# ScalarE evicts three of the four mixed PSUM banks in some rounds of a mixture of experts, VectorE one

## The chip, the cores and the metric

The kernel runs on one core of one Trainium2 chip. The metric is the device time of the whole program in microseconds (us), here the median of several runs. PE is TensorE, ACT is ScalarE, DVE is VectorE, POOL is GpSimd, SP is SyncE (it issues the DMAs); PEld is TensorE's weight load.

## The reference, cut to what matters

The program is one layer of a perceiver: cross attention, a state space model, and a feed-forward block whose experts are merged per token position. Only the last block bears on this change. For each of T = 64 positions it mixes the weights of E = 8 experts with gate values `g`, and then applies the mixed weights to the 32 rows of the batch at that position:

```
g  = gate.mean(axis=1)
W1 = einsum('be,eoi->boi', g, eW1)
b1 = g @ eb1
W2 = einsum('be,eoi->boi', g, eW2)
b2 = g @ eb2
y  = relu(einsum('bsi,boi->bso', x, W1) + b1[:, None, :])
y  = einsum('bsi,boi->bso', y, W2) + b2[:, None, :]
```

Here the index `b` of the gate counts the 64 positions; the inner size is 1024, the outer 256. The result is added to `x`.

## The kernel before, in words

`experts` (from L1710) is the last stage, some 300 of the 2534 us. The inner size is cut into FT = 8 blocks `ob` of 128. Each block has two *halves*, counted by `half = 2 * ob + second`, so there are 16 halves, and one more at the end that mixes nothing. In a half with `second == 0` TensorE mixes the first weights of block `ob` (two stages `st` of 128 columns, into the tiles W1), and beside that it applies the *second* weights W2 of the block before, `ob - 1`; in a half with `second == 1` it mixes the second weights of block `ob` into W2, and applies the first weights of the same block. The title's "some rounds" are those of the halves 2, 4, ..., 14: first weights are mixed, second weights are applied.

A half is eight *rounds* k = 0 to 7, all written out by hand on each engine; round number n = 4 * st + v counts them over the stage (0 to 127). In a round:

- `mix` on TensorE (matmuls at L1837) makes 32 products of 32x128 float16, which fill four PSUM banks: banks 0 and 1 are pair 0, banks 2 and 3 are pair 1. The last product of a pair increments `mixed[pair]`. There is one set of these four banks only, so round n + 1 may not write a pair before round n has been read out of it: L1845 waits for `kept_even` (pair 0), L1849 for `kept_odd` (pair 1). In odd rounds four of the products, all of pair 0 (`early`), are issued between the two waits; in even rounds both waits come first.
- The two pairs are read out into the float32 tiles W1 or W2 (128x1024 each): ScalarE takes pair v % 2 (`keep_mixed`, L1941), VectorE the other one (`keep_mixed`, L1973). They change sides from round to round.
- Behind `mix` on TensorE's queue stands the work of applying. In the halves of the change that is `apply2` (matmuls L1900, 16 of 128x256 float32 a round; for block 0 also the two bias products L1896), which fills one more bank, `u_done`; VectorE then adds that bank to X (`add`, L1980, behind its eviction of the same round). In the other halves it is `apply1` (L1866, L1871), whose banks ScalarE evicts (`keep_pre`, L1948), TensorE transposes (`turn`, L1879) and ScalarE evicts again with a Relu (`keep_turned`, L1952). The last such transposition and eviction of a block fall into round 0 of the half of the change.

Ahead of this, SP loads the natural weights (L1749) and has them transposed by DMA (L188), and POOL cuts them into high and low halves (L177, L181); SP waits for both `mixed` semaphores before it overwrites the rows of an older stage. Each engine's queue runs in the order written.

Of the kernel before, what the change touches and what calls it, by code (L numbers as in the profile page):

```python
# [18 lines left out]
ACT = mybir.ActivationFunctionType  # L19
AX_X = mybir.AxisListType.X  # L20

P = 128
B, T, C = 32, 64, 256
# [17 lines left out]
FT = DFF // P  # L41
# [1668 lines left out]
def experts(nc, a, out, sem, tensor_in, psum, X, ident, nhalf, xT, room):  # L1710
    NQ = T // 4
    with ExitStack() as ctx:
        sb = tensor_in(ctx)
        W1 = [sb(f"W1_{k}", [P, T, P]) for k in range(2)]
        W2 = sb("W2", [P, T, C])
        wnat = [sb(f"wnat{n}", [P, E, P]) for n in range(2)]
        cols = [room.cols, sb("wcol", [P, 16 * P], F16)[:, :]]
# [59 lines left out]
        def mix_psum(n):  # L1777
            return psum[:, 1024 * (n % 2):1024 * (n % 2) + 1024]
# [1 line left out]
        def apply_bank(n):  # L1780
            return bank(psum, 4 + n % 4)

        def mixed_out(st, u):
            s, cols = st % 4, slice(16 * u, 16 * u + 16)
            if s < 2:
                return W1[s][:, :, cols].rearrange("p t (g a) -> p t g a", a=2)
            return W2[:, :, (s - 2) * P + 16 * u:(s - 2) * P + 16 * u + 16].rearrange("p t (g a) -> p t g a", a=2)

        def mixed_in(n):
            return mix_psum(n).rearrange("p (g t a) -> p t g a", g=8, a=2)  # L1790

        @block.sync
        def _(sp):
# [29 lines left out]
        @block.tensor  # L1823
        def _(pe):
            def mix(st, v):
                n = 4 * st + v
                if n == 0:
                    pe.wait_ge(g_step, 7)
                    pe.wait_ge(eb_done, 1)
                if v == 0:  # L1830
                    pe.wait_ge(room.rows_in[st % 3], 64 * (st // 3) + 64)

                def step(i, pair):
                    h, g = divmod(i, 2)
                    for q in (2 * pair, 2 * pair + 1):
                        r = slice(32 * q, 32 * q + 32)
                        ins = pe.matmul(bank(psum, q)[:, P * h:P * h + P], tiles[st % 3][h][r, v, :],  # L1837
                                        Gbd[g][r, :, :].rearrange("p t a -> p (t a)"), start=(g == 0), stop=(g == 1))
                    if i == 7:
                        ins.then_inc(mixed[pair], 1)  # L1840


                early = 2 * (n % 2)
                if n:
                    pe.wait_ge(kept_even, n)  # L1845
                for i in range(early):
                    step(i, 0)
                if n:
                    pe.wait_ge(kept_odd, n)  # L1849
                for i in range(8):  # L1850
                    if i + early < 8:
                        step(i + early, 0)
                    step(i, 1)

            def apply1(ob, q):
                G, r = divmod(q, 4)
                if ob == q == 0:
                    pe.wait_ge(g_rows, 3)
                    pe.wait_ge(eb_done, 5)
                if q == 0:  # L1860
                    pe.wait_ge(kept_even, 16 * ob + 8)
                    pe.wait_ge(kept_odd, 16 * ob + 8)
                if r == 0 and ob:
                    pe.wait_ge(added, 8 * (ob - 1) + 4 + G + 1)
                ps = apply_bank(G)[:, r * P:(r + 1) * P]
                pe.matmul(ps, Gexp[0:96, 4 * q:4 * q + 4, :].rearrange("p t b -> p (t b)"), eb1s[0:96, ob * P:(ob + 1) * P],  # L1866
                          start=True, stop=False)
                for k in range(2):
                    for j in range(4):
                        t = 4 * q + j  # L1870
                        ins = pe.matmul(ps[32 * j:32 * j + 32, :], xT[:, k, t * B:(t + 1) * B], W1[k][:, t, :],  # L1871
                                        start=False, stop=(k == 1))
                if r == 3:
                    ins.then_inc(h_done, 1)

            def turn(ob, G):
                pe.wait_ge(hpre_kept, 4 * ob + G + 1)
                for r in range(4):
                    ins = pe.transpose(apply_bank(G)[:, r * P:(r + 1) * P], hpre[G % 2][:, r * P:(r + 1) * P], ident[:, :])  # L1879
                ins.then_inc(h_turned, 1)  # L1880

            def apply2(ob, q):
                Q, r = divmod(q, 2)
                if q == 0:
                    pe.wait_ge(kept_even, 16 * ob + 16)
                    pe.wait_ge(kept_odd, 16 * ob + 16)
                if q % 4 == 0:
                    pe.wait_ge(h_kept, 4 * ob + q // 4 + 1)
                if r == 0:
                    if Q < 4:  # L1890
                        pe.wait_ge(h_kept, 4 * ob + Q + 1)
                    else:
                        pe.wait_ge(added, 8 * ob + Q - 4 + 1)
                ps = apply_bank(4 + Q)[:, r * C:(r + 1) * C]
                if ob == 0:
                    pe.matmul(ps, Gexp[0:96, 4 * q:4 * q + 4, :].rearrange("p t b -> p (t b)"), eb2s[0:96, :],  # L1896
                              start=True, stop=False)
                for j in range(4):
                    t = 4 * q + j
                    ins = pe.matmul(ps[32 * j:32 * j + 32, :], hT[:, t * B:(t + 1) * B], W2[:, t, :],  # L1900
                                    start=(ob > 0), stop=True)
                if r == 1:
                    ins.then_inc(u_done, 1)

            def keep_clock(n):

                for _ in range(2 * n):
                    pe.matmul(apply_bank(2)[:, 0:2 * P], ident[:, :].bitcast(F16)[:, 0:P], ident[:, :].bitcast(F16), start=True, stop=True)  # L1908

            pe.wait_ge(wide, 2)  # L1910
            for m in range(2):
                ins = pe.matmul(psum[:, 1024:1024 + T], gW2w[:, m, :], hs[:, m, :], start=(m == 0), stop=(m == 1))
            ins.then_inc(g_mm, 1)

            for half in range(2 * FT + 1):
                ob, second = divmod(half, 2)
                for k in range(8):
                    if half < 2 * FT:
                        st, v = 2 * half + k // 4, k % 4
                        mix(st, v)  # L1920
                    if half == 0:
                        keep_clock(3 if k % 2 == 0 else 5)

                    if second:
                        for q in QUADS[k]:
                            apply1(ob, q)
                        if k in (2, 4, 6):
                            turn(ob, k // 2 - 1)
                    elif ob:
                        if k == 0:  # L1930
                            turn(ob - 1, 3)
                        for q in QUADS[k]:
                            apply2(ob - 1, q)

        @block.scalar
        def _(act):
            def keep_mixed(st, v):

                pair = v % 2
                act.wait_ge(mixed[pair], 4 * st + v + 1)  # L1940
                act.activation(mixed_out(st, 2 * v + pair), mixed_in(pair), ACT.Copy)\  # L1941
                   .then_inc(kept_odd if pair else kept_even, 1)

            def keep_pre(ob, G):
                act.wait_ge(h_done, 4 * ob + G + 1)
                if 4 * ob + G >= 2:
                    act.wait_ge(h_turned, 4 * ob + G - 1)
                act.activation(hpre[G % 2], apply_bank(G), ACT.Copy).then_inc(hpre_kept, 1)  # L1948

            def keep_turned(ob, G):  # L1950
                act.wait_ge(h_turned, 4 * ob + G + 1)
                act.activation(hT[:, 512 * G:512 * G + 512], apply_bank(G), ACT.Relu).then_inc(h_kept, 1)  # L1952

            for half in range(2 * FT + 1):
                ob, second = divmod(half, 2)
                for k in range(8):
                    if half < 2 * FT:
                        st, v = 2 * half + k // 4, k % 4
                        keep_mixed(st, v)
                    if second:  # L1960
                        if k in (2, 4, 6):
                            keep_turned(ob, k // 2 - 1)
                        if k % 2:
                            keep_pre(ob, k // 2)
                    elif ob and k == 0:
                        keep_turned(ob - 1, 3)

        @block.vector
        def _(dve):
            def keep_mixed(st, v):  # L1970
                pair = 1 - v % 2
                dve.wait_ge(mixed[pair], 4 * st + v + 1)
                dve.tensor_copy(mixed_out(st, 2 * v + pair), mixed_in(pair)).then_inc(kept_odd if pair else kept_even, 1)  # L1973

            def add(ob, Q):
                dve.wait_ge(u_done, 8 * ob + Q + 1)
# [109 lines left out]
```

## Time and profile before

| | |
|---|---|
| median of three runs | 2535.37 us (2529.61, 2535.37, 2535.54) |
| span of the profiled execution, first to last instruction | 2534.2 us |
| mean granted clock of TensorE in it | 0.991 |
| busy over the span: PE, DVE, ACT, POOL | 95%, 68%, 47%, 71% |
| the experts' rounds (halves 0 to 15) in the trace | 2235.0 to 2520 us |

Of the profiled execution the span is what is given, and no time of its own beside it; the span is 1.2 us under the median of the runs, which are not the same execution. A sum made on the trace is therefore made against 2534.2 us and 1.2 us is added. Times in rows are microseconds from the start of the span, "mean ns" excepted.

### The profile page before, as it was taken

The page shows a single profiled execution, that of the slowest core. Times are in us where ns is not written, and L with a number is a line of the kernel's source. Part 1 is how long each engine was busy: PE and PEld are TensorE (multiplying, and loading weights), DVE is VectorE, ACT ScalarE, POOL GpSimd, SP SyncE. Part 2 cuts the span into 40 slices and gives each one's busy share as a digit, 9 for nine tenths or more (in the row PEclk, how much of TensorE's full clock was granted, in tenths as well). Part 3 has the DMA queues.
Part 4 walks back from the last instruction along what each step waited for, and adds up shares of the span by engine and source line. Part 5 has one row for each costly group of instructions (what it writes and reads, how often), then busy time and mean ns, then how long its engine had stood idle before and what let it go on. Part 6 is the DMA issues. An engine that isn't in the chain of part 4 may idle for free. (4 is left out here: it accounts for less than half of the span.)

```text
span 2534.2 us, 60898 instructions
## 1 busy us (share of the span) xinstructions
PE 2404.7 (95%) x24196; PEld 1492.7 (59%) x24196; DVE 1734.8 (68%) x3179; ACT 1191.2 (47%) x2482; POOL 1800.9 (71%) x1395
## 2 busy tenths in 40 slices
PE   5999999999999999999999999999999788889998
PEld 3666666666666666666666666666653222355555
DVE  5666666666666666666666666666656899866775
ACT  3344443444434444444444443443335688645564
POOL 4878887878777787878788787878740499755441
PEclk8999999999999999999999999999999899999999
DMA  7899999999899998989998999989973300068773
GB/s 201 173 189 188 187 188 184 186 180 194 176 187 183 189 187 188 187 172 196 181 193 185 184 184 188 184 183 187 193 139 87 71 1 1 1 107 135 129 124 80
DMA packets 1153020, 397.44 MB, mean 157 GB/s; under 512 B 1071264, under 2 KB 1123120, under 8 KB 1152608
## 3 DMA queue, kind: packets, MB, share of 16 engines
q1 hardware_dynamic: 1152736, 393.55, 79.1%
q8 instruction: 191, 3.13, 0.5%
q14 instruction: 93, 0.76, 0.1%
HBM read 124.97 MB, written 4.19 MB: 51 GB/s over the span
## 5 line engine op out<-in xcount | busy, mean ns | idle before, releaser
L606 PE MATMUL psum<-yN,hT 128*128 128x384 f16 x3072 | 776.0, 327 | 12.0 <-DMA lT<-xT 8.5
L607 PE MATMUL psum<-yN,lT 128*128 128x192 f16 x3072 | 754.2, 246 | 0.0
L590 PE MATMUL psum<-yT,Q 128*128 128x512 f16 (+2 forms) x4096 | 744.9, 334 | 0.0
L590 PEld LDWEIGHTS psum<-yT,Q 128*128 128x128 f16 x4096 | 377.3, 97 | 374.3 <-issue 87.6
L896 DVE TENSOR_REDUCE mx<-psum 128x1 f32<-128x801 f32 (+1 forms) x512 | 500.0, 987 | 80.4 <-PE psum L590 71.1
L546 POOL TENSOR_TENSOR pl<-prob,ph 128x1601 f16<-128x1601 f32 x128 | 414.2, 3236 | 180.3 <-DVE ph L905 151.6
L546 POOL TENSOR_TENSOR xT<-xT 128x1601 f16<-128x1601 f32 x128 | 413.5, 3230 | 158.0 <-DVE xT L905 113.1
L769 ACT ACTIVATE xT<-psum,nb 128x1601 f32<-128x1601 f32 x128 | 204.5, 1597 | 500.6 <-DVE nb L898 494.9
L769 ACT ACTIVATE prob<-psum,nb 128x1601 f32<-128x1601 f32 x128 | 204.4, 1597 | 496.0 <-DVE nb L898 496.0
L606 PEld LDWEIGHTS psum<-yN,hT 128*128 128x128 f16 x3072 | 300.9, 98 | 204.6 <-issue 15.7
L905 DVE CAST xT<-xT 128x1601 f16<-128x1601 f32 x128 | 156.3, 1221 | 223.1 <-ACT xT L769 223.1
L607 PEld LDWEIGHTS psum<-yN,lT 128*128 128x128 f16 x3072 | 301.1, 98 | 6.3
L905 DVE CAST ph<-prob 128x1601 f16<-128x1601 f32 x128 | 148.7, 1162 | 224.4 <-ACT prob L769 224.4
L1973 DVE COPY W<-psum 128x1024 f32<-128x1024 f32 x128 | 156.6, 1223 | 80.8 <-PE psum L1837 80.2
L1555 ACT ACTIVATE h<-hs,dec 128x512 f32<-128x512 f32 x252 | 163.6, 714 | 26.3 <-POOL hs L1609 26.1
L1609 POOL TENSOR_SCALAR hs<-h 128x512 f32<-128x512 f32 x256 | 154.4, 616 | 28.9 <-DVE h L1509 12.0
L1512 DVE SCALAR_TENSOR_TENSOR h<-psum,Bb,h 128x512 f32<-128x512 f32 x252 | 169.9, 742 | 2.3 <-ACT h L1555 1.1
L1941 ACT ACTIVATE W<-psum 128x1024 f32<-128x1024 f32 x128 | 131.2, 1025 | 85.2 <-PE psum L1837 84.4
L513 POOL TENSOR_TENSOR yN<-stage,yN 128x768 f16<-128x768 f32 x96 | 157.9, 1644 | 7.7
L585 PE MATMUL psum<-yT,Q 64*128 64x512 f16 (+2 forms) x1024 | 131.9, 336 | 10.3 <-POOL yT L505 6.2
L915 DVE SCALAR_TENSOR_TENSOR psum<-psum,rden,Olo 128x192 f32<-128x192 f32 x256 | 108.9, 425 | 39.9 <-ACT Olo L787 12.9
L787 ACT ACTIVATE Olo<-psum,rden 128x192 f32<-128x192 f32 x256 | 107.3, 419 | 15.2 <-PE psum L610 15.1
(211 smaller groups left out, 3361.2 us busy)
## 6 DMA issues: line engine op xcount, KB each, us to landing
stage<-in_ctxN SPq DMA_DIRECT2D x96, 384.0 KB
wnat<-in_WF SPq DMA_DIRECT2D x31, 512.0 KB, 5.0
stage<-in_ctxT SPq DMA_DIRECT2D x32, 400.5 KB
stage<-in_ctxT SPq DMA_DIRECT2D x64, 200.2 KB
stage<-in_ctxT SPq DMA_DIRECT2D x32, 400.0 KB
stage<-in_ctxT SPq DMA_DIRECT2D x64, 200.0 KB
OT<-Oh SPq DMA_TRANSPOSE x256, 2.9
stage<-in_ctxR SPq DMA_DIRECT2D x64, 48.8 KB
```

The costliest lines, as they stand in the source:

```text
L513: pool.tensor_tensor(N_[:, m:m + 4, CTX:], v, N_[:, m:m + 4, 0:CTX], ALU.subtract).then_inc(piece_cut, 1)
L546: pool.tensor_tensor(pl[G % 2][:, 0:J], prob[G % 2], ph[G % 2][:, 0:J], ALU.subtract).then_inc(lo_kept, 1)
L590: ins = pe.matmul(psS[:, lo:hi], Q[p % 2][:, q, b, tt * P:(tt + 1) * P], yT[b][:, y, lo:hi], start=False, stop=(n == 3))
L606: pe.matmul(psO[:, 0:2 * CTX], hT[G % 2][:, n, :], yN[b][:, n, :], start=(n == 0), stop=False)
L607: pe.matmul(psO[:, 0:CTX], lT[G % 2][:, n, :], yN[b][:, n, 0:CTX], start=False, stop=False)
L769: act.activation(prob[G % 2], psS, ACT.Exp, bias=nb[:, G % 2:G % 2 + 1], scale=SCALE, accum_out=den[:, G % 4:G % 4 + 1]).then_inc(expd, 1)
L896: dve.tensor_reduce(mx[:, m + n:m + n + 1], psS[:, lo:hi], AX_X, ALU.max).then_inc(maxed, 1)
L905: dve.tensor_copy(ph[G % 2][:, 0:J], prob[G % 2]).then_inc(hi_kept, 1)
L1512: dve.scalar_tensor_tensor(h2[g][:, :], psU[g], Bb[:, g, t:t + 1], h1[g][:, :], ALU.mult, ALU.add).then_inc(h2_done, 1)
L1555: act.activation(h1[g][:, :], hs[g][(t + 1) % 2][:, :], ACT.Copy, scale=dec[:, g, t:t + 1]).then_inc(h1_done, 1)
L1609: pool.tensor_scalar(hs[g][t % 2][:, :], h2[g][:, :], 100.0, -100.0, ALU.min, ALU.max).then_inc(clipped, 1)
L1973: dve.tensor_copy(mixed_out(st, 2 * v + pair), mixed_in(pair)).then_inc(kept_odd if pair else kept_even, 1)
```

## The change

In rounds 8 to 127 whose half is even (`shared`: the halves 2, 4, ..., 14, so 56 rounds), ScalarE first evicts its own pair as before and then also the second bank (`LOWER`) of the other pair; VectorE evicts the first bank (`UPPER`) of that pair alone. A pair that is read out by two engines counts two increments for that round, and TensorE's waits ask for the new sums (`kept_by`). Nothing else is changed: the same products, the same banks, the same tiles.

```diff
-        def mixed_out(st, u):
-            s, cols = st % 4, slice(16 * u, 16 * u + 16)
+        def mixed_out(st, u, part=slice(0, 8)):
+            s, cols = st % 4, slice(16 * u + 2 * part.start, 16 * u + 2 * part.stop)
...
+        UPPER, LOWER = slice(0, 4), slice(4, 8)
+
+        def shared(n):
+            return n // 8 % 2 == 0 and 8 <= n < 16 * FT
+
+        def kept_by(pair, n):
+
+            return sum(2 if shared(m) and pair == 1 - m % 2 else 1 for m in range(n))
...
                 if n:
-                    pe.wait_ge(kept_even, n)
+                    pe.wait_ge(kept_even, kept_by(0, n))
                 for i in range(early):
                     step(i, 0)
                 if n:
-                    pe.wait_ge(kept_odd, n)
+                    pe.wait_ge(kept_odd, kept_by(1, n))
...
                 act.activation(mixed_out(st, 2 * v + pair), mixed_in(pair), ACT.Copy)\
                    .then_inc(kept_odd if pair else kept_even, 1)
+                if shared(4 * st + v):
+                    other = 1 - pair
+                    act.wait_ge(mixed[other], 4 * st + v + 1)
+                    act.activation(mixed_out(st, 2 * v + other, LOWER), mixed_in(other, LOWER), ACT.Copy)\
+                       .then_inc(kept_odd if other else kept_even, 1)
...
-                dve.tensor_copy(mixed_out(st, 2 * v + pair), mixed_in(pair)).then_inc(kept_odd if pair else kept_even, 1)
+                part = UPPER if shared(4 * st + v) else slice(0, 8)
+                dve.tensor_copy(mixed_out(st, 2 * v + pair, part), mixed_in(pair, part))\
+                   .then_inc(kept_odd if pair else kept_even, 1)
```

(`apply1` and `apply2` wait for `kept_by(0, ...)` and `kept_by(1, ...)` at their first product of a half, in place of the plain counts.)

## Rows read from the trace of the kernel before

**Rows 1.** The page, its first part: busy time of each engine.
```profile
PE 2404.7 (95%) x24196; PEld 1492.7 (59%) x24196; DVE 1734.8 (68%) x3179; ACT 1191.2 (47%) x2482; POOL 1800.9 (71%) x1395
```

**Rows 2.** Windows, rounds 1 to 7: us, busy PE, PEld, DVE, ACT, POOL, clock, DMA.
```profile
2279.95:2295.27 15.32, 15.09 (x351) 6.84 (x350) 12.77 (x15) 7.17 (x8) 8.19 (x16) 1.00 0.83 139
2316.14:2329.61 13.47, 12.06 (x337) 6.44 (x329) 12.79 (x15) 7.17 (x7) 8.21 (x16) 1.00 0.72 112
...
2489.14:2502.61 13.47, 12.06 (x337) 6.44 (x329) 12.79 (x15) 7.17 (x7) 0.46 (x1) 1.00 0.38 61
```

**Rows 3.** The chain that ended last, in half 8.
```profile
2386.73 0.68 PE psum L1837 x32
...
2387.47 1.11 issue
2388.58 0.68 DVE X L1980
...
2389.27 1.24 DVE W L1973
...
2390.59 0.68 PE psum L1837 x32
```

**Rows 4.** Timeline of half 8, rounds 0 to 3, in order of start.
```profile
2383.01 1.02 ACT L1941 ACTIVATE W<-psum 128x1024 f32<-128x1024 f32 x1
...
2383.93 0.59 ACT L1952 ACTIVATE Q<-psum 128x512 f32<-128x512 f32 x1
...
2384.72 0.64 PE L1837 MATMUL psum<-Gbd,wrow 32*128 32x128 f16 x32
...
2385.45 1.02 ACT L1941 ACTIVATE W<-psum 128x1024 f32<-128x1024 f32 x1 [0.94 <-PE psum L1837]
2385.46 1.21 DVE L1973 COPY W<-psum 128x1024 f32<-128x1024 f32 x1
...
2387.39 1.02 ACT L1941 ACTIVATE W<-psum 128x1024 f32<-128x1024 f32 x1 [0.92 <-PE psum L1837]
2387.44 1.23 DVE L1973 COPY W<-psum 128x1024 f32<-128x1024 f32 x1 [0.16 <-PE psum L1837]
...
2388.47 0.87 PE L1837 MATMUL psum<-Gbd,wrow 32*128 32x128 f16 x32
...
2389.28 1.07 PE L1900 MATMUL psum<-W,Q 128*32 128x256 f32 x16
2389.39 1.02 ACT L1941 ACTIVATE W<-psum 128x1024 f32<-128x1024 f32 x1 [0.97 <-PE psum L1837]
```

**Rows 5.** Timeline at the end of half 8: rounds 7, and 0 of half 9.
```profile
2396.94 1.22 DVE L1973 COPY W<-psum 128x1024 f32<-128x1024 f32 x1
...
2398.93 1.03 ACT L1941 ACTIVATE W<-psum 128x1024 f32<-128x1024 f32 x1 [0.84 <-PE psum L1837]
```

**Rows 6.** Groups of lines in half 8 (2383 to 2398.9).
```profile
L1973 DVE COPY W<-psum 128x1024 f32<-128x1024 f32 x8 | 9.8, 1223 | 1.4 <-PE psum L1837 1.4
...
L1980 DVE TENSOR_TENSOR X<-psum,X 128x512 f32<-128x512 f32 x8 | 5.5, 686 | 0.6 <-PE psum L1900 0.6
...
L1948 ACT ACTIVATE hpre<-psum 128x512 f32<-128x512 f32 x1 | 0.6, 598 | 0.4 <-PE psum L1871 0.4
```

**Rows 7.** The DMA queue's waits, from 2277 us on (us in total, times, longest).
```profile
SPq L187 <- PE psum L1837: 36.1, 18, 3.4
```

**Rows 8.** Windows in half 0 (columns as in rows 2).
```profile
2238.70:2243.40 4.70, 3.41 (x80) 2.42 (x80) 4.57 (x5) 2.05 (x2) 4.70 (x6) 1.00 0.14 28
...
2248.00:2252.00 4.00, 3.97 (x73) 2.75 (x74) 1.95 (x3) 1.48 (x2) 0.90 (x3) 0.50 1.31 197
```

**Rows 9.** Timeline of TensorE in half 0.
```profile
2242.22 1.26 PE L1908 MATMUL psum<-ident 128*128 128x256 f16 x10
2248.03 1.04 PE L1837 MATMUL psum<-Gbd,wrow 32*128 32x128 f16 x32 [4.55 <-DMA wrow<-wcol]
...
2251.41 2.31 PE L1908 MATMUL psum<-ident 128*128 128x256 f16 x10
```

More of the change, by code:

```diff
@@ L1781, in apply_bank, with mixed_in @@
             return bank(psum, 4 + n % 4)
-        def mixed_out(st, u):
-            s, cols = st % 4, slice(16 * u, 16 * u + 16)
+        def mixed_out(st, u, part=slice(0, 8)):
+            s, cols = st % 4, slice(16 * u + 2 * part.start, 16 * u + 2 * part.stop)
             if s < 2:
                 return W1[s][:, :, cols].rearrange("p t (g a) -> p t g a", a=2)
-            return W2[:, :, (s - 2) * P + 16 * u:(s - 2) * P + 16 * u + 16].rearrange("p t (g a) -> p t g a", a=2)
-        def mixed_in(n):
-            return mix_psum(n).rearrange("p (g t a) -> p t g a", g=8, a=2)
+            lo = (s - 2) * P
+            return W2[:, :, lo + cols.start:lo + cols.stop].rearrange("p t (g a) -> p t g a", a=2)
+        def mixed_in(n, part=slice(0, 8)):
+            return mix_psum(n)[:, P * part.start:P * part.stop].rearrange("p (g t a) -> p t g a", t=T, a=2)
+        UPPER, LOWER = slice(0, 4), slice(4, 8)
[3 more added lines that the diff above has]
+            return sum(2 if shared(m) and pair == 1 - m % 2 else 1 for m in range(n))
         @block.sync
@@ L1860, in apply1 @@
                 if q == 0:
-                    pe.wait_ge(kept_even, 16 * ob + 8)
-                    pe.wait_ge(kept_odd, 16 * ob + 8)
+                    pe.wait_ge(kept_even, kept_by(0, 16 * ob + 8))
+                    pe.wait_ge(kept_odd, kept_by(1, 16 * ob + 8))
                 if r == 0 and ob:
@@ L1884, in apply2 @@
                 if q == 0:
-                    pe.wait_ge(kept_even, 16 * ob + 16)
-                    pe.wait_ge(kept_odd, 16 * ob + 16)
+                    pe.wait_ge(kept_even, kept_by(0, 16 * ob + 16))
+                    pe.wait_ge(kept_odd, kept_by(1, 16 * ob + 16))
                 if q % 4 == 0:
```

## The prediction

> **What bounds the kernel now.** I read the page first: TensorE is busy 95% of the span [rows 1], but that is an average over stages, so the question is what ends each round in the seven halves that the change touches. Windows laid from ScalarE's eviction of round 1 to that of the next half's round 0 hold seven round steps each [rows 2]. Six of the seven halves (4 to 14) take 13.47 or 13.48 us, that is 1.924 us a round; in them VectorE is busy 12.79 us, 95% of the time, TensorE 12.06 us (1.72 us a round, 0.20 idle) and ScalarE 7.17 us, about half. Half 2 is different: 15.32 us with TensorE busy 15.09, because of its bias products; TensorE is its bound. So in six halves VectorE sets the pace. The chain of waits says the same [rows 3]: a mix, then VectorE's addition and its copy without a break between them, then the next mix. The mix and the rest of TensorE's round lie beside the addition. VectorE's round is 1.22 us for the copy and 0.69 us for the addition [rows 6], 1.91 us.
>
> The reader should also see what VectorE's addition does for the order: while it runs, TensorE refills the banks that VectorE has just emptied. The time from the end of VectorE's copy to the start of ScalarE's next eviction, which is the release, the mix and the start of the reader, is 2385.46 + 1.21 = 2386.67 to 2387.39, so 0.72 us, and 2388.67 to 2389.39, 0.72 again [rows 4]; at the end of the half 2398.16 to 2398.93, 0.77 [rows 5]. The seven gaps of half 8 lie between 0.71 and 0.77, mean 0.73. That is hidden today.
>
> **The change, part by part.** *VectorE's copy* goes from 128x1024 to 128x512 in 56 rounds. No 128x512 copy stands here; the nearest row is the addition, also 128x512 from PSUM, 0.69 us [rows 6]; half of 1.22, 0.61, is the lower end. VectorE's round becomes about 1.38 us and falls off the path; at either end it is 0.5 us or more under every other term below, so it is costed at nothing, with its whole wait as cover.
>
> *ScalarE's second eviction* is new: 56 of 128x512. ScalarE's own 128x512 copies take 598 ns [rows 6], and a 512-column eviction queued right behind a 1024-column one starts 0.92 us after it (2383.01 to 2383.93), a little before the first has ended [rows 4]. So the second eviction is out 0.92 + 0.60 = 1.52 us after the first began. ScalarE works 1.52 us in a round, less than VectorE's present 1.91. Taken by busy time, that is a gain.
>
> *But the second eviction stands in front of the next mix.* What TensorE waits for next, by the diff, is the sum of both increments of the pair that was split. After an odd round that is pair 0, which L1845 waits for ahead of any product; after an even round it is pair 1 (L1849), and only four products of pair 0 go first. There is one set of these banks, so the next mix can't start before ScalarE has finished; and ScalarE's next eviction can't start before that mix has filled its pair. ScalarE has no other work to put in between, as VectorE had its addition. The 0.73 us that was hidden is now in the loop: eviction, eviction, release, mix, eviction. The round is 1.52 + 0.73 = 2.25 us. TensorE's apply (1.07 us [rows 4]) runs beside the two evictions and is done before them; the addition starts when it ends, 0.96 us after the eviction began, and is out at 1.65, before VectorE's next eviction is due at 2.25, so neither adds.
>
> *Round 0 of a half* changes nothing: TensorE is still at the transposition and the apply when ScalarE's second eviction is out, at 2383.01 + 1.52 = 2384.53, and the next mix starts at 2384.72 [rows 4] with 0.06 us for the release (2388.41 to 2388.47 [rows 4]). The Relu eviction L1952 moves 0.5 us back, behind the new eviction, to about 2385.1, still ahead of ScalarE's next eviction at 2385.45; what reads it is an apply of round 3, from 2389.28. Cost nothing; without that cover it would be its 0.6 us seven times, 4 us.
>
> *Queues.* No DMA and no instruction of SP or POOL moves. SP waits for `mixed` and issues its transposes later as the rounds slow; it already waits for TensorE 36.1 us in 18 waits [rows 7], so the transfers keep their slack, and they hide none of the loss.
>
> **The sum.** Seven steps of 2.25 us are 15.75 us. Against 13.47 that is +2.28 us in each of six halves, 13.7; against half 2's 15.32 it is +0.43. Together +14.1 us, on the span of 2534.2 is 2548.3; the median of the runs is 1.2 us above that span, so 2549.5. The ends: the new eviction at half of 1.02, 0.51, and the shortest gap, 0.71, give 0.92 + 0.51 + 0.71 = 2.14 a round, 6 x 1.51 = +9 us with half 2 unchanged; no overlap (1.03), 0.60 and 0.77 give 2.40, 6 x 3.33 + 1.48 = +21. I take the middle terms as they are ScalarE's own rows at the same shapes. So 2544.5 to 2557 for this case; the three runs spread 6 us downwards from the median.
>
> **Rivals.** *Busy time decides (faster, 0.07).* If VectorE's relief is what counts and the next mix does not have to wait for the second eviction, the round falls to TensorE's own 1.72 us: 42 x 0.20 = 8.6 us less, 2526.8. For it: VectorE is 95% busy in these rounds and ScalarE half idle [rows 2]. Against it: the single set of banks. It decides only if both evictions are out within 1.92 - 0.73 = 1.19 us of the first one's start, and my rows say 1.52. The Trainium skill speaks for this rival: Perfetto Trace Analysis (Optimizing Scalar/DVE Operations) says that where DVE is saturated, moving some of its work to the Scalar engine may make sense. By that rule the time would be this rival's; the trace agrees that VectorE is saturated (95%), but shows the loop beside it.
>
> *The wait pays in one parity only (same, 0.05).* If the products ahead of L1849 cover enough, or the split rounds are not the ones I read, about half of the 49 steps pay: +7, 2542.5. Against: `n // 8` is the half, and only even ones are chosen; and four products of 32 are under 0.1 us of a mix's 0.6.
>
> *TensorE's clock falls (slower still, 0.04).* Its idle grows from 0.20 to 0.53 us a round. In half 0 ten products of L1908 take 2.31 us at the lower level (0.50 of full, so 1.2 GHz) against 1.26 at 2.4 GHz, 1.83 times [rows 8, 9]. TensorE's round would be 1.72 x 1.83 = 3.15 us, 49 x 0.90 = 44 us on top of mine, 2593; half of it if the clock is low half of the time, 2571. Against: it fell after TensorE had stood idle 4.55 us [rows 9], and in the stretch before, with 3.41 of 4.70 us busy (73%), the granted clock was 1.00 [rows 8]; the new round has 1.72 of 2.25, 76%, with half-microsecond pauses. The Trainium skill, TensorE: Matmul & The Clock Gate (A second HAM failure mode: psum-queue depth-cycling), reports a kernel in which frequent small idles between matmul groups made the clock go back and forth. By that rule the time would be this rival's; the stretch just named speaks against it here.
>
> **How the numbers follow.** The loop through ScalarE has 0.84, and gives 2549.5. About 0.3%, 7.6 us, is what a measurement of this kernel can tell from no change, so slower means above 2543, faster below 2527.8. Slower 0.84 + 0.04 = 0.88, same 0.05, faster 0.07. The range is the case's own, 2544.5 to 2557, with 2.5 us below for the runs' spread and towards the second rival, and 1 above: 2542 to 2558. It leaves out the first and third rivals.
>
> **What would show it.** In the changed trace: windows of rounds 1 to 7 of 15.7 us in all seven halves, TensorE's busy time in them as now; ScalarE's second eviction 0.6 us, starting 0.92 after the first; `mix` released by ScalarE and not by VectorE in every such round; VectorE busy about 1.4 us of 2.25; the odd halves and all other stages as before; granted clock 1.00. Wrong, if a mix starts before the second eviction ends, if the step is under 2 us, or if the odd halves get shorter by what the even ones lose.

## The result, and the profile after

The changed kernel takes 2546.46 us (median of four runs, 2544.22 to 2550.39) against 2534.11 us before (four runs): 12.35 us more, ratio 1.0051, interval 1.0038 to 1.0063. It is slower by more than 0.3%; 2549.5 us had been forecast, 2542 to 2558 as the range.

The page of the changed kernel, its first part, answers to [rows 1]: VectorE is busy 32 us less, ScalarE 26 us more, TensorE the same.

```profile
PE 2405.7 (95%) x24196; PEld 1492.6 (59%) x24196; DVE 1702.9 (67%) x3179; ACT 1217.5 (48%) x2538; POOL 1798.8 (71%) x1395
```

The windows of rounds 1 to 7, halves 2, 4, 8 and 14 (columns as in [rows 2]):

```profile
2275.35:2291.23 15.88, 15.52 (x351) 7.07 (x350) 9.39 (x15) 10.59 (x15) 8.19 (x16) 1.00 0.78 135
2312.64:2328.34 15.70, 12.17 (x337) 6.43 (x329) 9.67 (x15) 10.58 (x15) 6.83 (x15) 1.00 0.76 120
2385.60:2401.30 15.70, 12.17 (x337) 6.43 (x329) 9.68 (x15) 10.58 (x14) 5.36 (x11) 1.00 0.65 127
...
2495.22:2510.92 15.70, 12.17 (x337) 6.43 (x329) 9.69 (x15) 10.58 (x14) 0.58 (x1) 1.00 0.43 53
```

Read them against [rows 2]: 13.47 has become 15.70 in six halves, 15.32 has become 15.88 in half 2. That is 6 x 2.23 + 0.56 = 13.9 us. In these six halves no engine is near full any more: TensorE 12.17 of 15.70 us, ScalarE 10.58, VectorE 9.68. The granted clock is 1.00 throughout. So no engine's own work fills the longer stretch, and the chain of waits of half 8 shows the loop that does (start, us, what):

```profile
2387.83 1.02 ACT W L1951
2388.86 0.50 ACT W L1956
2389.35 0.05 issue
2389.40 0.64 PE psum L1847 x28
2390.05 0.02 issue
2390.07 1.02 ACT W L1951
```

Eviction, second eviction (L1956), release, mix, eviction: 2.24 us, with VectorE nowhere in it, where [rows 3] had VectorE's copy and addition. The groups of half 8 (2383 to 2401) give the prices, and answer to [rows 6]:

```profile
L1951 ACT ACTIVATE W<-psum 128x1024 f32<-128x1024 f32 x8 | 8.2, 1023 | 4.8 <-PE psum L1847 4.8
L1997 DVE TENSOR_TENSOR X<-psum,X 128x512 f32<-128x512 f32 x8 | 5.5, 692 | 3.7 <-PE psum L1910 3.7
L1989 DVE COPY W<-psum 128x512 f32<-128x512 f32 x8 | 5.5, 690 | 3.8 <-PE psum L1847 3.8
L1956 ACT ACTIVATE W<-psum 128x512 f32<-128x512 f32 x8 | 4.7, 592 | 0.0
```

And the timeline, against [rows 4], shows who waits. The 28 products that remain after the four early ones start 0.06 us after L1956 is out, at 2388.75 + 0.59 = 2389.34:

```profile
2388.75 0.59 ACT L1956 ACTIVATE W<-psum 128x512 f32<-128x512 f32 x1
2388.87 0.69 DVE L1997 TENSOR_TENSOR X<-psum,X 128x512 f32<-128x512 f32 x1 [0.30 <-PE psum L1910]
2388.91 0.28 PE L1847 MATMUL psum<-Gbd,wrow 32*128 32x128 f16 x4
2389.40 0.63 PE L1847 MATMUL psum<-Gbd,wrow 32*128 32x128 f16 x28 [0.20 <-ACT W L1956]
2389.95 0.69 DVE L1989 COPY W<-psum 128x512 f32<-128x512 f32 x1 [0.39 <-PE psum L1847]
2389.96 1.07 PE L1910 MATMUL psum<-W,Q 128*32 128x256 f32 x16
2390.07 1.02 ACT L1951 ACTIVATE W<-psum 128x1024 f32<-128x1024 f32 x1 [0.72 <-PE psum L1847]
```

From ScalarE's first eviction of half 0 to that of the last round the stage grew from 283.7 to 297.1 us, 13.4 us. The profiled span grew by 8.2 us only, as this execution reached the experts 5.1 us earlier (2229.9 against 2235.0), in stages that the change doesn't touch. So in the experiments below the windows of rounds 1 to 7 are the measure of the mechanism, and the ratio that of the whole.

### The profile page after: what moved, and what is told of

The parts are those of the page before. It is cut to its first block and busy times, and to the rows that moved or that the text cites. A ratio compares the mean times of both kernels' runs of the same rounds, so it can differ in the third digit from the quotient of the medians.

```text
span 2542.4 us, 60954 instructions
## 1 busy us (share of the span) xinstructions
PE 2405.7 (95%) x24196; PEld 1492.6 (59%) x24196; DVE 1702.9 (67%) x3179; ACT 1217.5 (48%) x2538; POOL 1798.8 (71%) x1395
## 5 line engine op out<-in xcount | busy, mean ns | idle before, releaser
L1989 DVE COPY W<-psum 128x1024 f32<-128x1024 f32 (+1 forms) x128 | 126.7, 990 | 97.5 <-PE psum L1847 97.2
```

## The experiments

All windows are those of rounds 1 to 7, from ScalarE's eviction of round 1 to that of the next half's round 0. Runs of the kernel before beside the first four experiments had a median of 2538.99 us, beside the next three 2537.85, beside the last two 2538.04.

**Take the second eviction away.**

```diff
-            return sum(2 if shared(m) and pair == 1 - m % 2 else 1 for m in range(n))
+            return n
...
-                if shared(4 * st + v):
-                    other = 1 - pair
-                    act.wait_ge(mixed[other], 4 * st + v + 1)
-                    act.activation(mixed_out(st, 2 * v + other, LOWER), ...
```

> The changed kernel without ScalarE's second eviction: bank LOWER of the split pair is not read out at all in the 56 rounds, so part of W1 keeps older values. Theory (a loop eviction, eviction, release, mix through ScalarE): the loop shrinks to 1.02 + 0.73 = 1.75 us, TensorE's own work is 1.72, so rounds 1 to 7 take 12.2 to 12.7 us in place of 15.70, in six halves 1.0 us less than before the change; the program near 2528, ratio about 0.997. Rival (the loss comes from elsewhere: two engines reading one pair, the doubled counts, VectorE's shorter copy): windows stay near 15.7, ratio 1.005.

Measured: 12.75 us in four of the six halves (13.00 and 13.18 in two), ratio 0.9988 (0.9979 to 0.9998), 2534.53 us. The window of half 6, and ScalarE in half 8:

```profile
2353.84:2366.59 12.75, 11.36 (x337) 6.22 (x329) 9.67 (x15) 7.17 (x7) 5.25 (x10) 1.00 0.78 149
```

```profile
2392.03 1.02 ACT L1951 ACTIVATE W<-psum 128x1024 f32<-128x1024 f32 x1 [0.79 <-PE psum L1847]
2393.86 1.03 ACT L1951 ACTIVATE W<-psum 128x1024 f32<-128x1024 f32 x1 [0.80 <-PE psum L1847]
```

Without the second eviction the whole loss is gone. VectorE's half copy is still there, so it isn't what costs. The sharing of a pair and the doubled counts are gone with the eviction: one engine alone reads the pair, and `kept_by` gives the plain count. This run doesn't tell them from the eviction; the halved one and the first of the reordered ones below, which keep both, do. The step is 1.82 us, not the 1.75 expected: the gap from the end of ScalarE's eviction to its next was 0.79 to 0.80 here, not 0.73. So the gain over the kernel before is only 0.1 us a round, and the ratio of 0.997 was missed.

**Keep ScalarE's work, but let no mix wait for it.** The second instruction reads a tile in SBUF in place of the bank, and TensorE waits for it at the start of the next half's apply alone.

```diff
-            return sum(2 if shared(m) and pair == 1 - m % 2 else 1 for m in range(n))
+            return n
...
+                if q == 0 and ob:
+                    pe.wait_ge(spare, 8 * ob)
...
-                    act.activation(mixed_out(st, 2 * v + other, LOWER), mixed_in(other, LOWER), ACT.Copy)\
-                       .then_inc(kept_odd if other else kept_even, 1)
+                    act.activation(mixed_out(st, 2 * v + other, LOWER), hT[:, 0:512].rearrange(...), ACT.Copy)\
+                       .then_inc(spare, 1)
```

> The changed kernel with ScalarE's second instruction of the same shape and the same output tile, but read from an SBUF tile and counted on a semaphore of its own, which TensorE waits for only at the start of the next half's apply. Bank LOWER is not read out, so part of W1 holds other values. Theory (what costs is that the mix waits for it): rounds near 1.75 us, 12.2 to 12.9 us for rounds 1 to 7, as without it, program near 2528. Rival (ScalarE's added busy time itself, 0.6 us a round, costs): stays near 15.7 us, program near 2547.

Measured: the same 12.75 us in four halves (one had 14.06, one 13.19, for pauses of TensorE), ratio 0.9990 (0.9978 to 1.0002), 2535.02 us where 2528 had been expected. The window and ScalarE's timeline of that kernel:

```profile
2346.64:2359.40 12.76, 11.34 (x336) 6.14 (x329) 9.68 (x15) 11.04 (x15) 5.61 (x11) 1.00 0.71 128
```

```profile
2347.56 0.65 ACT L1959 ACTIVATE W<-Q 128x512 f32<-128x512 f32 x1
2348.47 1.02 ACT L1954 ACTIVATE W<-psum 128x1024 f32<-128x1024 f32 x1 [0.26 <-PE psum L1848]
2349.39 0.65 ACT L1959 ACTIVATE W<-Q 128x512 f32<-128x512 f32 x1
2350.29 1.02 ACT L1954 ACTIVATE W<-psum 128x1024 f32<-128x1024 f32 x1 [0.24 <-PE psum L1848]
```

ScalarE does slightly more than in the changed kernel (0.65 us in place of 0.59; 11.04 us busy), and the step is 1.82 us all the same. So ScalarE's time by itself costs nothing here. What is left to cost is that the next mix waits for the eviction, or that ScalarE reads the bank at all, which this run leaves out too; the halved eviction and the first of the reordered runs, which do read it, tell these apart.

**Halve it.**

```diff
-                    act.activation(mixed_out(st, 2 * v + other, LOWER), mixed_in(other, LOWER), ACT.Copy)\
+                    act.activation(mixed_out(st, 2 * v + other, slice(4, 6)), mixed_in(other, slice(4, 6)), ACT.Copy)\
```

> The changed kernel with ScalarE's second eviction cut to 256 of the 512 columns of bank LOWER; the other 256 are not read out, so part of W1 keeps older values. Theory: the round follows the length of that eviction, 0.92 + 0.38 + 0.73 = 2.03 us (0.38 from ScalarE's 1.02 and 0.60 us for 1024 and 512 columns), rounds 1 to 7 take 14.2 us, +0.75 in six halves, none in half 2: program near 2539. Rival (a fixed price for a second reader or a second wait): stays at 15.7 us.

Measured: 14.20 or 14.21 us in all six halves, ratio 1.0017 (1.0004 to 1.0030), 2542.84 us. The eviction takes 0.38 us where it took 0.59, and the step is 2.03 in place of 2.24: between these two lengths the step follows one to one. The pair is still read by two engines and counted twice, and 0.92 + 0.38 + 0.72 is 2.02, which leaves no room for a fixed price of either.

```profile
2387.78 1.02 ACT L1951 ACTIVATE W<-psum 128x1024 f32<-128x1024 f32 x1 [0.66 <-PE psum L1847]
2388.70 0.38 ACT L1956 ACTIVATE W<-psum 128x256 f32<-128x256 f32 x1
2389.79 1.02 ACT L1951 ACTIVATE W<-psum 128x1024 f32<-128x1024 f32 x1 [0.72 <-PE psum L1847]
```

**Was VectorE the bound before?** The kernel before, with the addition cut to 64 columns:

```diff
-                dve.tensor_tensor(x, apply_bank(4 + Q), x, ALU.add).then_inc(added, 1)
+                dve.tensor_tensor(x[:, 0:64], apply_bank(4 + Q)[:, 0:64], x[:, 0:64], ALU.add).then_inc(added, 1)
```

> The kernel before, with VectorE's addition cut from 512 to 64 columns a round, so most of the experts' result is not added. Theory (in the kernel before the same loop stood behind VectorE's busy time, nearly as long): VectorE's copy 1.22 + gap 0.70 to 0.73 = 1.92 to 1.95 us, so no gain: rounds 1 to 7 take 13.3 to 13.7 us against 13.47, though VectorE works 0.5 us less a round. Rival (VectorE's busy time was what bound it): the round falls to TensorE's 1.72 to 1.75 us, 12.0 to 12.3 us, program 8 us less, near 2526.

Measured: 13.40 or 13.41 us in all six halves, against 13.47; ratio 0.9993 (0.9984 to 1.0002). VectorE is busy 9.45 us in place of 12.79 in such a window [rows 2], and that buys 0.07:

```profile
2386.82:2400.22 13.40, 12.05 (x337) 6.44 (x329) 9.45 (x14) 7.16 (x7) 4.79 (x10) 1.00 0.73 146
```

Its chain of waits no longer holds the addition and is as long:

```profile
2388.68 1.03 ACT W L1941
2389.72 0.05 issue
2389.76 0.77 PE psum L1837 x26
2390.54 0.02 issue
2390.56 1.23 DVE W L1973
2391.79 0.09 issue
2391.89 0.63 PE psum L1837 x30
2392.52 0.02 issue
2392.54 1.03 ACT W L1941
```

The two rounds shown take 3.86 us round the single set of banks, by ScalarE's copy in one round and VectorE's in the other. VectorE's own work for two rounds was 2 x 1.91 = 3.82. Step by step the two kernels are the same from ScalarE's third eviction of half 8 on (2.00, 1.86, 1.99, 1.83, 1.99, 1.87 us in both); the 0.07 us is the step ahead of them, 1.94 before and 1.86 here. The kernel before stood at two limits at once, and lifting one shows the other.

**Break the loop.** If ScalarE always has pair 0 and TensorE refills it first, the second eviction can run beside that.

```diff
-                early = 2 * (n % 2)
+                early = 8 if shared(n) else 2 * (n % 2)
...
-                pair = v % 2
+                pair = 0 if shared(4 * st + v) else v % 2
...
-                pair = 1 - v % 2
+                pair = 1 if shared(4 * st + v) else 1 - v % 2
```

> The same three-to-one split, but in the 56 rounds ScalarE always takes pair 0 and the second bank of pair 1, VectorE always the first bank of pair 1, and TensorE makes all of pair 0 before it waits for pair 1. Theory: ScalarE's second eviction then runs while TensorE refills pair 0, which is what ScalarE reads next, so the loop is broken and the round is the longest engine: ScalarE 1.45 to 1.55 us, TensorE 1.04 for the apply plus twice the mix of one pair, 0.29 us each if the products go at the present rate (1.62 in all), up to 0.57 each if 16 products of one pair take as long as the 32 of two (2.18). Rounds 1 to 7 of halves 4 to 14: 11.5 to 15.3 us, against 13.47 before and 15.70 after the change. Rival (it is ScalarE's load, or the sharing of a pair, that costs): stays at 15.7.

Measured: 13.65 us, ratio 1.0006 (0.9997 to 1.0016). Pair 1 is read by two engines and counted twice as in the change, so neither is what cost 15.70. ScalarE is out of the chain; what is left in it is TensorE alone:

```profile
2388.36 0.80 PE psum L1847 x32
2389.15 1.00 PE psum L1910 x16
2390.15 0.98 PE psum L1847 x32
2391.14 1.00 PE psum L1910 x16
```

So the loop is broken, 2.05 of the 2.23 us per half come back, but a mix made one pair after the other takes 0.80 to 0.98 us where the interleaved one took 0.64, and the last step into the next half is 2.31 us. In the round of 0.80 us shown first, pair 1's products start at 2388.53, ahead of the last of pair 0 at 2388.69, although all of pair 0 is written first. So TensorE did not start them in the order written, as the words on the kernel have it. ScalarE's second eviction had been out at 2388.08 there. In the mix of 0.98 us behind it, it was out at 2390.46 only, and pair 1 starts at 2390.52, behind the last of pair 0 at 2390.49. Half 2, where TensorE had no slack, went to 16.57 us.

**Cover the wait with half of the apply.** As the last, with

```diff
+                if between:
+                    between()
                 if n:
                     pe.wait_ge(kept_odd, kept_by(1, n))
```

where `between` is the first of the round's two `apply2`.

> As v1_pair0_ahead, and in rounds 1 to 7 TensorE runs the first half of the round's apply between the mix of pair 0 and that of pair 1, so that the wait for pair 1 (ScalarE's second eviction, 1.58 us after the first began) is covered by 0.52 us of work. Theory: equal to v1_pair0_ahead where TensorE is the bound, up to 0.15 us a round shorter where it still waits for the second eviction there; 11.4 to 15.3 us for rounds 1 to 7. Rival (each break between products and applies costs TensorE more than the wait): longer than v1_pair0_ahead.

Measured: 16.06 us, ratio 1.0079 (1.0059 to 1.0100): longer than the last, as the rival had it, and than the change itself. The chain gives the price of a pair by itself, and further up, in half 7, that of both pairs interleaved:

```profile
2389.66 0.57 PE psum L1847 x32
...
2395.21 0.55 PE psum L1847 x16
2395.76 0.57 PE psum L1912 x8
2396.33 0.55 PE psum L1847 x16
2396.88 0.57 PE psum L1912 x8
```

16 products of one pair take 0.55 us, nearly as long as 32 of both pairs interleaved (0.57); 2 x 1.12 = 2.24 us a round.

**Count the two banks of pair 1 apart, and make the second one last** (the sides as above, 24 products, then a wait, then 8):

```diff
+                    for i in range(8):
+                        step(i, 0)
+                        step(i, 1, (2,))
+                    pe.wait_ge(kept_odd, kept_by(1, n))
+                    for i in range(8):
+                        step(i, 1, (3,))
```

> The same split with the sides of v1_pair0_ahead and a count for each of the two banks of pair 1: TensorE makes pair 0 and the first bank of pair 1 together (24 products) and only the second bank (8 products) after ScalarE's second eviction. Theory: ScalarE's next eviction depends on the 24 alone, which start 1.08 us after its first began and take 0.43 us at the present rate, so the round is 1.55 to 1.6 from ScalarE or 1.62 from TensorE if 8 products of one bank go at the present rate, up to 2.0 if they go one by one (0.053 us for 128 columns each at 2.4 GHz, as the rows of L1837 follow each other no faster in one bank): rounds 1 to 7 take 11.4 to 14.0 us. Rival (it is ScalarE's load that costs): stays at 15.7.

Measured: 13.75 to 13.91 us in five halves, 14.51 in one with a pause of 0.60 us of TensorE's issue, ratio 1.0023 (1.0013 to 1.0033). The mix takes 0.80 to 0.98 us again. The trace bears out the rate "in one bank" of which the expectation speaks, and with it the upper end: in half 8 the last eight products of a mix start at 2390.54, 2390.61 and then one every 0.055 to 0.056 us, up to 2390.94.

**How much ahead?** The sides of the first of these three, in halves 4 to 14 alone:

```diff
-                early = 8 if shared(n) else 2 * (n % 2)
+                early = 6 if shared(n - 1) else 2 * (n % 2)
...
-            return n // 8 % 2 == 0 and 8 <= n < 16 * FT
+            return n // 8 % 2 == 0 and 32 <= n < 16 * FT
```

> The sides of v1_pair0_ahead, in halves 4 to 14 alone (half 2 as in the kernel before), with 12 of pair 0's 16 products ahead of the wait for pair 1 and the last 4 beside pair 1's first 4, also in the round after the last one shared. Theory (a round is the longer of ScalarE's loop through the last products of pair 0 and TensorE's work, in which products of one pair alone go at about half the rate of interleaved ones): ScalarE 1.52 + 0.06 + 0.14 + 0.05 = 1.77, TensorE 0.75 + 1.00 = 1.75, so 1.75 to 1.85 a round, rounds 1 to 7 of halves 4 to 14 12.2 to 13.0 us against 13.47 before, ratio 0.997 to 0.999. Rival (the mix apart costs TensorE what the split saves, whatever the share ahead): 13.4 to 13.8 us as in v1_pair0_ahead, ratio 1.000.

> As w6_ahead_six_steps with 8 products ahead and 8 of pair 0 beside pair 1's first 8. Theory: the loop through ScalarE grows by another 4 pairs of products after its second eviction, 1.52 + 0.06 + 0.28 + 0.05 = 1.91 us, TensorE 0.66 + 1.00; rounds 1 to 7 take 13.0 to 13.6 us. Rival (TensorE's mix is what counts, and more of it interleaved is better): shorter than w6_ahead_six_steps.

Measured with six: 13.25 us, 0.22 less than before, TensorE busy all of it:

```profile
2390.38:2403.63 13.25, 13.25 (x338) 8.32 (x334) 9.68 (x15) 10.59 (x15) 4.46 (x9) 1.00 0.62 133
```

But the next half's round 0 to 1 takes 2.44 us where it took 2.11, as its mix is taken apart too, so nothing is left: ratio 1.0001 (0.9991 to 1.0010). The 1.75 to 1.85 us a round was missed, 1.89 came: TensorE's mix takes 0.89 us in the chain, not 0.75. With four: 14.03 us, ratio 1.0014 (1.0006 to 1.0023), 2.00 us a round against 1.91 expected; ScalarE's loop is back in the chain, and the mix behind the second eviction takes 0.41 us in it, not 0.28. No version of the split was faster than the kernel before.

## Why the prediction came out

- *The loop through ScalarE* was the reason given, and it is shown from three sides: without the second eviction, with an instruction of its length that no mix waits for, and with half of it, the step goes to 1.82, 1.82 and 2.03 us from 2.24. Its terms: 0.92 us from start to start (0.92), 0.59 for the second eviction (0.60), 0.72 to 0.76 for release and mix (0.73); 2.24 measured, 2.25 forecast.
- *The sum*: 13.4 us in six halves, 13.7 forecast; 0.56 in half 2, 0.43 forecast. The half 2 that the forecast compared with held a pause of TensorE of some half a microsecond: in other runs where TensorE is its bound it takes 14.86 or 14.87 us. The changed kernel's half 2 held a shorter pause (one step of 2.41 us among steps of 2.23 to 2.27); without it it would take 15.70, so the change costs it nearer 0.8, and the 0.56 that came so near to 0.43 did so by luck. The medians moved by 12.35 us, the stage by 13.4; the interval of the ratio, 9.6 to 16.0 us, holds both.
- *VectorE's copy* at 512 columns takes 0.69 us, as its nearest row said, and is off the path. The Relu eviction moved back by half a microsecond (to 2384.55, with ScalarE's round 0 eviction at 2383.15) and round 0 kept its 2.45 us.
- *The second rival*, a wait in one parity only, is out: the steps of half 8 are 2.23, 2.24, 2.27, 2.23, 2.23, 2.23 and 2.27 us, odd and even alike.
- *What failed* is a step of the first part: "So in six halves VectorE sets the pace". With most of the addition gone the same halves take 13.40 us. VectorE's 95% was real, and so was a loop of the same length round the banks. The forecast had both numbers, 1.91 and 1.22 + 0.73, and called the second hidden.
- From it follows the wrong price of the *first rival*, a fall to TensorE's 1.72 us and a gain of 8.6. Where nothing waits for the second eviction the step is 1.82 us, since ScalarE's 1024-column eviction and the mix still make a loop: 6 x (13.47 - 12.75) = 4.3 us, with ratios of 0.9988 and 0.9990, the second not told from 1. The condition that the forecast gave this rival, both evictions out within 1.19 us, is the one for no loss; for 1.72 us a round they would have to be out within 1.72 - 0.73 = 0.99 us, and the first takes 1.02 alone.
- The Trainium skill (Perfetto Trace Analysis, Optimizing Scalar/DVE Operations) says that moving some work to Scalar may make sense where DVE is saturated; here DVE was 95% busy, and the runs show that relieving it alone had next to nothing to give, 0.07 us a half. The same page, under Identifying Dependency Chains, has one look up the semaphores that an instruction is waiting on; here it was such waits, followed from instruction to instruction, that told the time.
- *The clock*: granted 1.00 in halves 1 to 15 of the changed kernel, with TensorE busy 78% of the 15.70 us of six of them. A clock that goes back and forth with small idles, as the Trainium skill reports it of another kernel (TensorE: Matmul & The Clock Gate, A second HAM failure mode: psum-queue depth-cycling), did not show in this trace.
- *The odd halves* were forecast as before. They differ between the two traces by up to 0.9 us, in part by pauses of TensorE's issue that fall into other halves each time (half 1 took 18.51 us before and 19.40 after, half 5 18.83 and 18.20); undisturbed ones are the same, 18.06 and 18.07 for half 9.

## What to carry to other kernels

Before work is moved off the busiest engine, follow one buffer round: who empties it, who refills it, and what the emptying engine does meanwhile. With the one set of banks of this kernel, the second eviction that the refill waits for added its length to the round although its engine was half idle, until another limit took over (1.82 us here). An engine at 95% may stand beside a loop of the same length; cut its work down in an experiment before paying for its relief.

## What was not expected of the hardware

The matmuls that fill the banks use 32 rows each, and each bank has its own group of rows, so a pair uses two of the four groups. In the trace of the split of pair 1's banks, products that go into one bank alone follow each other every 0.055 to 0.056 us, while those of banks filled side by side start 0.002 to 0.005 us apart. So the time of a mix goes by the products that one bank gets, eight, and not by the number of banks: 16 products of one pair took 0.55 us and 32 of both pairs interleaved 0.57 in one trace. An order that takes the pairs apart pays nearly twice for its products. By this rate the mix with six steps ahead is 0.57 + 6 x 0.056 = 0.91 us, an estimate; 0.89 was measured.
